# Both heads of a pair packed in the partitions for the attention of slots 0 and 1

**Trace summary.** One profiled execution on the slowest core, in us unless ns is written; L12 is line 12 of the kernel. 1 busy time (PEld: TensorE's weight loads), 2 busy tenths in 40 slices (PEclk: granted clock), 3 DMA queues, 4 the chain that ended last, 5 costly groups with the idle time before them and its releaser, 6 DMA issues.

```text
span 896.0 us, 13475 instructions; the slowest of 8 cores (886.7 to 896.0 us)
## 1 busy us (share of the span) xinstructions
PE 758.8 (85%) x4852; PEld 424.2 (47%) x4852; DVE 673.3 (75%) x977; ACT 408.4 (46%) x660; POOL 81.6 (9%) x129
## 2 busy tenths in 40 slices
PE   0288868378787978868788999999999999999998
PEld 0033323123333322223474868476584865848645
DVE  1466868758898885989889799969598695985840
ACT  1488967346865576656442526043150421504200
POOL 3121110001000101011000001010000100001010
PEclk9999989566575689889899999999999999999999
DMA  8999998999439696887792024232131321213041
GB/s 197 234 239 263 187 235 189 208 202 230 122 120 221 203 298 212 263 242 261 195 302 99 24 48 72 47 61 58 24 72 25 65 54 24 51 22 49 1 88 54
DMA packets 60448, 124.60 MB, mean 139 GB/s; under 512 B 22488, under 2 KB 29024, under 8 KB 56288
## 3 DMA queue, kind: packets, MB, share of 16 engines
q0 software_dynamic: 22384, 54.80, 30.9%
q1 hardware_dynamic: 38000, 68.94, 25.1%
HBM read 112.45 MB, written 25.17 MB: 154 GB/s over the span
## 4 chain that ended last, share of the span: by engine, by line
PE 59%; DVE 15%; DMA 13%; issue 5%; ACT 5%; SPq 2%; POOL 1%; DVEq 0%; ACTq 0%; POOLq 0%
PE psX L874 11%; PE psY L874 11%; PE psOT L855 11%; PE psV L855 6%; PE psS L855 6%; DMA xs<-xoth 4%; DMA WA<-wv_in 3%; PE psY L686 3%; PE psOT L751 2%; SPq L430 2%; DMA wst<-wfc_in 2%; DMA gat<-gat 2%; DMA wpq_scr<-uq 2%; DVE nmf L1066 2%; DVE wfcT L1033 2%
## 5 line engine op out<-in xcount | busy, mean ns | idle before, releaser
L874 PE MATMUL psX<-wpT,hq 128*128 128x512 bf16 x448 | 134.1, 381 | 3.2 <-DVE hq L1184 3.2
L874 PE MATMUL psY<-wpT,hq 128*128 128x512 bf16 x448 | 133.8, 380 | 0.0
L1157 DVE TENSOR_REDUCE hpart<-h 128x256 f32<-128x1024 f32 x56 | 107.9, 1927 | 11.1 <-ACT h L1424 10.6
L1424 ACT ACTIVATE h<-psV,bfc 128x256 f32<-128x256 f32 x64 | 30.3, 473 | 187.8 <-PE psV L855 187.7
L855 PE MATMUL psOT<-xqT,wfcT 128*128 128x256 bf16 x896 | 107.0, 273 | 0.0
L855 PEld LDWEIGHTS psOT<-xqT,wfcT 128*128 128x128 bf16 x896 | 87.7, 98 | 10.1
L686 PE MATMUL psY<-lnT,WA 128*128 128x512 bf16 x256 | 63.4, 400 | 18.8 <-ACT lnT L1297 14.8
L1183 DVE TENSOR_TENSOR hq<-h,hM 128x1024 bf16<-128x1024 f32 x64 | 78.0, 1218 | 1.8 <-DVE hM L1165 1.8
L855 PE MATMUL psV<-xqT,wfcT 128*128 128x256 bf16 x512 | 67.2, 275 | 6.3 <-DMA xqT<-xq1a 5.9
L1424 ACT ACTIVATE h<-psOT,bfc 128x256 f32<-128x256 f32 x112 | 52.8, 472 | 38.6 <-PE psOT L855 38.6
L874 PEld LDWEIGHTS psX<-wpT,hq 128*128 128x128 bf16 x448 | 43.9, 98 | 55.2 <-issue 4.4
(11 more groups left out here) (166 smaller groups left out, 1263.6 us busy)
## 6 DMA issues: line engine op xcount, KB each, us to landing
wst<-wfc_in SPq DMA_DIRECT2D x16, 1024.0 KB, 8.2
wst<-wpj_in SPq DMA_DIRECT2D x16, 1024.0 KB, 9.8
xs<-xoth POOLq DMA_DIRECT2D x24, 512.0 KB, 11.9
xr<-xown POOLq DMA_DIRECT2D x16, 512.0 KB, 9.1
wpq_scr<-uq SPq DMA_DIRECT2D x16, 512.0 KB, 8.2
xt<-y SPq DMA_DIRECT2D x16, 512.0 KB, 4.0
wpT<-wpq_scr SPq DMA_DIRECT2D x16, 512.0 KB, 8.0
y<-ob POOLq DMA_DIRECT2D x28, 256.0 KB, 4.8
```

Of the source, the lines that this page charges most:

```text
L874: return E.matmul(ps.rearrange("p (c n) -> p c n", n=64), hq[(8 * g + e // 4) % 12][:, e % 4, 128 * u:128 * u + 128], wpT[:, 8 * hf:8 * hf ...
L1157: E.tensor_reduce(out=dst, in_=h[:, 4 * c:4 * c + 4, :].rearrange("p e t -> p t e"), axis=AXX, op=ALU.max, apply_absolute_value=True)._wai ...
L1424: E.activation(out=h[:, e, :], in_=fbank[b][:, 0:256], func=ACT.Gelu, bias=bfc[:, e:e + 1])._wait_ge(s_fc1, NE * of + e + 1).then_inc(s_ge ...
```

**Timings so far.**

| what | value |
|---|---|
| time, median of 3 runs | 897.68 us (896.88 to 901.49) |
| the profiled execution | 897.59 us, span 896.0 us |
| PE / DVE / ACT / POOL busy, share of the span | 85% / 75% / 46% / 9% |
| chain that ended last | PE 59%, DVE 15%, DMA 13%, issue 5%, ACT 5% |
| stretch 187 to 225 us | PE 29.21, DVE 32.74, ACT 25.54 us busy of 38.0; TensorE clock 0.69 of full |
| stretch 225 to 265 us | PE 34.46, DVE 35.46, ACT 27.55 us busy of 40.0; clock 0.62 |
| stretch 265 to 314 us | PE 38.42, DVE 43.75, ACT 28.73 us busy of 49.0; clock 0.62 |

**Reference program.**

```python
summary = mean of the 64 layernormed tokens that end at 0, 64, 128, ...   # 128 per sequence
q = x @ Wq + bq;  k = summary @ Wk + bk;  v = summary @ Wv + bv            # 16 heads of 64
scores = q @ k.T / 8, a token sees the summaries that end at or before it
x = x + softmax(scores) @ v @ Wo + bo
x = x + lowprec_linear(gelu(lowprec_linear(layernorm(x), w_fc)), w_proj)
# lowprec_linear: inputs and weights rounded in blocks of 32 to a shared exponent, 3 mantissa bits
```

**Modification.** For slots 0 and 1 only (M = 32 and 64), the heads of a pair are put side by side in the partitions. kB holds the keys block-diagonally (head par in the rows 64 par to 64 par + 63 and in its own columns, zeros elsewhere), vB the values and oneB the ones in the same way. The scores of both heads come from one matmul with 2M columns of weights into one bank of psY, and pair n uses bank n % 2, so that the scores of pair n wait for exponential n - 1 instead of n. The first product for the maxima is packed too. To have the values in all four quarters, summT is written four times, and the table of the selector is laid out anew. Slots 2 and 3 keep their form.

```diff
 # GpSimd, prep
-                E.wait_ge(s_apply, 14)
+                E.wait_ge(s_apply, 15)
                 load_sel(0)
+                E.memset(kB.bitcast(F32), 0.0).then_inc(s_zero, 1)
+                E.memset(vB.bitcast(F32), 0.0).then_inc(s_zero, 1)
 # TensorE, prep: the first product
+                            if s < 2:
+                                for k in range(4):
+                                    m = 4 * half + k
+                                    E.matmul(prod[:, half, 2 * M * k:2 * M * k + 2 * M].rearrange("p (a q c) -> p a q c", a=2, c=32),
+                                             qT[:, m, lo:lo + 128], kB[:, m, 0:s + 1].rearrange("p q a c -> p a q c"),
+                                             start=(k == 0), stop=False, skip_group_check=True)
 # TensorE, prep: the values, Q = all 128 columns for s < 2, else R
-                            E.matmul(ps[R, :], summT[:, j, R], WA[:, j, 512 * hf:512 * hf + 512],
+                            E.matmul(ps[Q, :], summT[:, j, Q], WA[:, j, 512 * hf:512 * hf + 512],
 # TensorE, scores
-                    else:
+                    elif 2 <= n < 16:
+                        E.wait_ge(s_exp, n - 1)
+                    elif n >= 16:
                         E.wait_ge(s_exp, n)
+                    if s < 2:
+                        ps = psY[0:2 * M, 512 * (n % 2):512 * (n % 2) + 512]
+                        E.matmul(ps, kB[:, m, 0:s + 1].rearrange("p q a c -> p (q a c)"), qT[:, m, 512 * s:512 * s + 512],
+                                 start=True, stop=False)
+                        E.matmul(ps, sel[s][:, m, 0:2 * M], nmT[s], start=False, stop=True).then_inc(s_score, 1)
 # TensorE, mix
+                    if s < 2:
+                        E.matmul(psS, oneB[0:2 * M, :], eTs[k][0:2 * M, 0, :], start=True, stop=True)
+                    if s < 2:
+                        E.matmul(psV, vB[0:2 * M, m, :], eTs[k][0:2 * M, 0, :], start=True, stop=True).then_inc(s_mix, 1)
 # VectorE, prep
+                    if s < 2:
+                        E.tensor_copy(out=summT.rearrange("p j (q c) -> p j q c", c=32),
+                                      in_=turned.unsqueeze(2).broadcast_to([128, KT, 4, 32])
+                                      )._wait_ge(s_sumt, s + 1).then_inc(s_summT, 1)
+                        for par in range(2):
+                            pr = slice(64 * par, 64 * par + 64)
+                            E.tensor_tensor(out=kB[pr, :, s, par, :], in0=psT[pr, 0:256].rearrange("p (m c) -> p m c", c=32),
+                                            in1=bkr[pr].unsqueeze(2).broadcast_to([64, 8, 32]), op=ALU.add)
 # ScalarE, prep, behind the write of vv
+                    if s < 2:
+                        for par in range(2):
+                            pr = slice(64 * s + 32 * par, 64 * s + 32 * par + 32)
+                            ins = E.activation(out=vB[pr, :, 64 * par:64 * par + 64],
+                                               in_=psOT[pr, :].rearrange("p (m a d) -> p m a d", a=2, d=64)[:, :, par, :],
+                                               func=ACT.Identity)
 # ScalarE, exponents
+                    if s < 2:
+                        dst, src = eTs[k][0:2 * M, 0, :], psY[0:2 * M, 512 * k:512 * k + 512]
```

More of the change, by code:

```diff
@@ L100, in select_table @@
                 h = 2 * m + par
+                if s < 2:
+                    both = sel[s, :, m, :].reshape(128, 2, 2, 32)
+                    both[64 * par + h, :, par] = 1.0
+                    both[64 * par + 16 + h, :, par] = 1.0
+                    both[64 * par + 32:64 * par + 40, s, par] = mb
+                    continue
                 sel[s, 64 * par + h, m, :] = 1.0
@@ L219, in build_nc @@
     vv = at("vv", [128, D], BF16, R3 + 41216)
+    kB = at("kB", [128, NPAIR, 2, 2, 32], BF16, R3 + 34816)
+    vB = at("vB", [128, NPAIR, 128], BF16, R3 + 47360)
+    oneB = at("oneB", [128, 128], BF16, R3 + 36864)
     sel = [at(f"sel{i}", [128, NPAIR, 128], BF16, o) for i, o in enumerate((R3 + 43264, R3 + 69888))]
@@ L386, in build_nc @@
         s_nmpad, s_nmturn, s_nmT = sem("nmpad"), sem("nmturn"), sem("nmT")
-        s_value, s_vv = sem("value"), sem("vv")
+        s_value, s_vv, s_zero = sem("value"), sem("vv"), sem("zero")
         s_score, s_exp, s_mix, s_rden, s_oT = sem("score"), sem("exp"), sem("mix"), sem("rden"), sem("oT")
@@ L449, in load_x2 @@
                     E.wait_ge(s_sums, 2 * NSTEP)
+                    E.wait_ge(s_mix, 16)
                 E.dma_start(out=xt, in_=y_out[128 * t:128 * t + 128, :])._wait_ge(s_xm[t % 4], 16 * (t // 4 + 1)).then_inc(s_xt, 16)
@@ L693, in prep @@
                     R = slice(32 * s, 32 * s + 32)
+                    Q = slice(0, 128) if s < 2 else R
                     M = 32 * (s + 1)
@@ L716, in prep @@
                     ps2 = psOT if s < NSLOT - 1 else psX
-                    prod = ps2.rearrange("p (a r) -> p a r", a=2)[:, :, 0:n * M].rearrange("p a (m c) -> p a m c", c=M)
+                    prod = ps2.rearrange("p (a r) -> p a r", a=2)[:, :, 0:n * M]
                     E.wait_ge(s_kT, s + 1)
@@ L724, in prep @@
                             E.wait_ge(s_nmf, UNIT0[s] + i)
[L725 to L731, removed]
+                        lo = 512 * s + 128 * u
+                        for half in range(2):
+                            if s < 2:
[4 more added lines that the diff above has]
+                                             start=(k == 0), stop=False, skip_group_check=True)
+                            else:
+                                pr = slice(64 * half, 64 * half + 64)
+                                for m in range(m0, m0 + n):
+                                    E.matmul(prod[:, half, M * (m - m0):M * (m - m0) + M], qT[pr, m, lo:lo + 128],
+                                             kT[pr, m, 0:M], start=(m == m0), stop=False, skip_group_check=True)
+                            ins = E.matmul(prod[:, half].rearrange("p (k c) -> p k c", c=M)[:, :, 32 * s:32 * s + 32], oneT[:, u, :],
                                            mneg.unsqueeze(1).broadcast_to([8, n, 32]), start=False, stop=True,
@@ L750, in prep @@
                         for j in range(8):
-                            E.matmul(ps[R, :], summT[:, j, R], WA[:, j, 512 * hf:512 * hf + 512],
+                            E.matmul(ps[Q, :], summT[:, j, Q], WA[:, j, 512 * hf:512 * hf + 512],
                                      start=(j == 0), stop=False)
-                        ins = E.matmul(ps[R, :], orow[:, 0:32], brow[:, 512 * hf:512 * hf + 512],
+                        ins = E.matmul(ps[Q, :], orow[:, Q], brow[:, 512 * hf:512 * hf + 512],
                                        start=False, stop=True)
@@ L769, in scores @@
                         E.wait_ge(s_sel[s % 2], 16 * (s // 2 + 1))
+                    if s < 2:
[3 more added lines that the diff above has]
+                        E.matmul(ps, sel[s][:, m, 0:2 * M], nmT[s], start=False, stop=True).then_inc(s_score, 1)
+                        yield
+                        yield
+                        continue
                     for par in range(2):
@@ L790, in mix @@
                         E.wait_ge(s_rden, 2 * n - 1)
-                    for par in range(2):
-                        E.matmul(psS[64 * par:64 * par + 64, :], ones64[0:M, :], eTs[k][0:M, par, :],
-                                 start=True, stop=True)
+                    if s < 2:
+                        E.matmul(psS, oneB[0:2 * M, :], eTs[k][0:2 * M, 0, :], start=True, stop=True)
+                    else:
+                        for par in range(2):
+                            E.matmul(psS[64 * par:64 * par + 64, :], ones64[0:M, :], eTs[k][0:M, par, :],
+                                     start=True, stop=True)
                     if m == 0:
@@ L915, in vector_program @@
             E.memset(ones64, 1.0)
+            for q in range(4):
+                for a in range(2):
+                    E.memset(oneB[32 * q:32 * q + 32, 64 * a:64 * a + 64], 1.0 if q % 2 == a else 0.0)
             E.memset(orow, 1.0).then_inc(s_ones, 1)
@@ L1050, in prep @@
                         E.wait_ge(s_apply, 13)
-                    E.tensor_copy(out=summT[:, :, R], in_=psO_b16[:, 0:256].rearrange("p (j c) -> p j c", c=32)
-                                  )._wait_ge(s_sumt, s + 1).then_inc(s_summT, 1)
+                    turned = psO_b16[:, 0:256].rearrange("p (j c) -> p j c", c=32)
+                    if s < 2:
+                        E.tensor_copy(out=summT.rearrange("p j (q c) -> p j q c", c=32),
+                                      in_=turned.unsqueeze(2).broadcast_to([128, KT, 4, 32])
+                                      )._wait_ge(s_sumt, s + 1).then_inc(s_summT, 1)
+                    else:
+                        E.tensor_copy(out=summT[:, :, R], in_=turned)._wait_ge(s_sumt, s + 1).then_inc(s_summT, 1)
                     yield
@@ L1056, in prep @@
```

(38 more changed lines are left out.)

**Estimate beforehand.** Between about 150 and 315 us no engine is full; a chain of waits between VectorE and TensorE, with the scalar engine at slot ends, bounds it. 4.0 us added, about 4 taken back: no change, 898 us, 8 in 10 between 892 and 903.

**Effect.** Change in run time: +0.47%.

The kernel with the change takes 903.17 us (median of 20 runs, 900.36 to 928.62), the kernel before 899.47 us in the same comparison. The ratio is 1.0047, 95% interval 1.0032 to 1.0061: slower by 0.47%, or 4.2 us (2.9 to 5.5). In some executions, with the change or without, the cores of one die run at a lower clock and the time is longer (up to 928.62 us with the change, 957.46 before); the ratios, and the differences in us worked out from them, leave these out, and so differ a little from the medians. The forecast was no change, 898 us between 892 and 903.

A forecast was written before the change was run, and what follows sets the result against it.

The forecast's parts named there:

- What was added: Preparing slots 0 and 1: 2.4 us for value writes, 1.6 us for summaries and keys of slot 1, 4.0 on the path.
- That slot 0 hides its part: Slot 0's wider summary copy and key writes, 1.6 us, hide under TensorE's 11.29 us wait for the value weights.
- What was taken back: Mixing pairs of slots 0 and 1: about 4 us off the path, 2 from matmuls, 2 from exponentials with the second bank.
- Matmuls: Four 512-column matmuls per pair instead of eight: 0.2 us each for mix and scores, some 6 us of TensorE, 2 on path.
- Exponentials: Scalar engine, slots 0 and 1: 1.00 to 0.58 us each, 7 us in all; with the second bank 2 us on path.
- Second bank: Scores of slots 0 and 1: together with the shorter exponentials, another 2 us off the path.
- The contrary case: Extra writes stay on the path, overlapped matmuls give nothing back: about 902 us; slower by over 0.5% had chance 0.25.

**Why the prediction was wrong.**

**The main cause.** The change is slower by 4.2 us (2.9 to 5.5) because preparing the packed layout puts new work on the path, and the packed attention gives almost nothing back. With the change's writes alone, the attention in its old form, the kernel takes 5.1 us more than before (3.2 to 7.0); with the packed attention alone, without the writes, 0.9 us less (2.4 less to 0.5 more). Together they make 4.2, the measured loss; that the sum fits so closely is luck with such intervals.

**What was added: right in the main.** The forecast put 4.0 us on the path: 2.4 for the block-diagonal values (two 512-wide activations per slot, between the values of one slot and the summary of the next), 1.6 for the summaries and keys of slot 1. Traced, the value writes take 1.17 us in slot 0 and 1.19 in slot 1, the fourfold copy to summT 0.4 us more than the single one (0.69 against 0.29; the estimate had been about 1.0), the two key writes 0.85: 3.6 us in all. Without the value writes the kernel is 3.0 us faster than with the change, 1.2 us above before; without the key writes it takes 3.5 us more than before, 0.7 better than the change, which by time alone is within the scatter.

**That slot 0 hides its part: right for what stands before the wait.** TensorE still waits for the value weights after slot 0's keys (9.44 us on the slowest core with the change, 11.29 on that of before), so slot 0's wider copy and key writes cost nothing there. The value writes of slot 0 come after that wait and are paid: from the start of vv to the next slot's summary it is 2.12 us on each core, 1.04 before.

**What was taken back: wrong, and this is the step that failed.** The forecast set 4 us against the cost: 2 from fewer matmuls, 2 from shorter exponentials and the second bank; the second 2 us it counted although it said that the chain hardly shows the exponentials. With the packed attention alone the runs show 0.9 (2.4 less to 0.5 more).

- *Matmuls.* The forecast gave each mix 0.2 us and the scores as much, from 1.06 us for four half matmuls against 0.86 for two full ones. The 1.06 ran to the end of the last matmul, with its pipeline; the 0.86 was two starting steps without it. Read alike, the gain is nil. Two half matmuls take 0.63 us together, as long as one of them: they start 3 or 4 ns apart and run side by side. One packed matmul takes 0.61 to 0.63. From the first sum to the end of the products it is 1.06 us before (277.57 to 278.63) and 1.03 us after (279.11 to 280.14). The Trainium skill, "TensorE: Matmul & The Clock Gate", section "The mechanism" of part 3, says that matmuls in different tile positions of the array overlap and start about 4 ns apart; the trace of before agrees, with 3 ns between the starts and 0.63 us for the pair. So the array had been packed already, by two instructions instead of one.
- *Exponentials.* They fall from 1.00 to 0.58 or 0.59 us as forecast. The Trainium skill, "ScalarE: Activation LUTs", section "Step-by-step: what each stage is for", gives 0.833 ns per element of the free axis; 0.42 us for 512 elements agrees, at 0.82 ns. Sixteen of them free 6.7 us of scalar-engine time, but with the packed attention alone the scalar engine waits 7.4 to 13.2 us between about 183 and 314 us for the products of a pair, against 4.5 to 6.6 before (the eight cores of one execution each), some 3 us more by their medians. Between 187 and 314 us it is busy 75.6 us instead of 82.4 (medians), and the kernel is hardly shorter: the time became idle time.
- *Second bank.* The scores no longer wait for the exponential before (3.6 us in that stretch before, 2.76 of it just ahead of slot 2's keys). TensorE then stands before those keys for 4.32 us with the change (4.35 with the packed attention alone) instead of 1.69, since VectorE writes them 6.9 us after its copy of the summaries in all three.

In the preparation of slot 3 what sets the pace is untouched: the first products of slot 3 on TensorE take turns with their maxima on VectorE, in steps of 2.95, 4.07 and 2.99 us with the change, against 2.96, 4.12 and 2.98 before, and the sums and products of slot 1 lie in the time between. The change takes nothing off VectorE and adds 3.0 us to it (676.3 busy against 673.3).

**The contrary case came true.** The prediction's own sentence for the slower end was that the extra writes stay on the path and nothing is given back because the matmuls overlapped already, at about 902 us. That is what happened, at 903.17. In size the miss is small: 903.17 lies 0.17 us above the range, and 0.47% still inside the half per cent to which the forecast gave a chance of 0.50. It is the gain set against the cost that was wrong.

**What stays open.** At the start of slot 3's preparation the traces account for about 2.4 us of lateness (97.65 against 95.23 us after the landing of the value weights). At the first feed-forward matmul, some 253 us after that landing, the change is 3.4 us late, its writes alone 2.7, and the packed attention alone 2.1 early, of which only 0.9 shows in its time (medians of the eight cores of one execution each). The signs are those of the measured times, but the cores of one execution differ by 4 to 8 us there, so how the lateness grows from 2.4 to the measured 4.2 us was not isolated.

**What to carry to other kernels.**

Before packing two half matmuls into one, look whether the halves already run side by side: if a pair takes as long as one of them, the packed form saves an instruction and no time. Measure both forms from start to start, or both to the end, never one each way. Price the layout that a packing needs (block-diagonal copies, zeros, replicas) where it is made: here 1.17 us of writes between two dependent stages moved the second by 1.08 us, while the time saved on the scalar engine, which waits for the others there, became idle time.

**What the runs showed of the hardware.**

Two matmuls that write the two halves of the partitions (ones or values of 64 columns each) overlap even though both read the same rows: 0.63 us for the pair (277.57 us, before), as for the scores (284.67 us), whose two matmuls read different rows. A VectorE write of 64 partitions took as long as one of 128 (kB 0.41 and 0.43 us, kT 0.42, with 256 elements each), and the copy to summT with four times the elements takes 0.69 us instead of 0.29.
